# Gated cross-attention block: where the routing of the experts is computed, and on which engine the low part of their product

**Profile.** How to read it: one execution, slowest core, us unless ns; L and a number is a source line. 1 busy time by engine, 2 the same in 40 slices (tenths; PEclk the granted TensorE clock), 3 DMA queues, 4 the chain that set the end, 5 groups by cost and what they waited for, 6 DMA issues and landing times. The chain is left out here.

```text
span 1524.5 us, 25895 instructions
## 1 busy us (share of the span) xinstructions
PE 1364.4 (89%) x9850; PEld 973.8 (64%) x9850; DVE 996.9 (65%) x1781; ACT 834.9 (55%) x1168; POOL 516.2 (34%) x550
## 2 busy tenths in 40 slices
PE   3999999999999999999997569999989999776774
PEld 3747648467485574664853558888878888655552
DVE  4487695885966958769667544444455556559985
ACT  3494783955937739469385223334323333248875
POOL 1031121211321213022200325555535545427765
PEclk9999999999999999999999579999999999998875
DMA  7845908639268185491740553434324352200000
GB/s 216 285 158 181 321 11 288 216 87 316 107 206 303 30 291 189 121 341 48 231 184 1 174 152 96 121 96 121 96 70 124 82 135 72 82 2 8 8 14 28
DMA packets 113284, 213.89 MB, mean 140 GB/s; under 512 B 43736, under 2 KB 82656, under 8 KB 111136
## 3 DMA queue, kind: packets, MB, share of 16 engines
q1 hardware_dynamic: 112256, 209.92, 43.7%
q0 software_dynamic: 928, 2.62, 0.6%
HBM read 147.20 MB, written 65.31 MB: 139 GB/s over the span
## 5 line engine op out<-in xcount | busy, mean ns | idle before, releaser
L572 ACT ACTIVATE probs<-ps 128x1024 f32<-128x1024 f32 (+1 forms) x416 | 413.9, 1028 | 32.9 <-PE ps L464 32.9
L719 DVE TENSOR_SCALAR probs<-probs,prob_max 128x1024 f32<-128x1024 f32 (+1 forms) x416 | 336.0, 821 | 69.7 <-ACT probs L572 64.0
L479 PE MATMUL ps<-probs,vaug 128*32 128x256 f32 (+1 forms) x3328 | 264.2, 391 | 8.9 <-DVE probs L719 8.6
L1196 DVE TENSOR_TENSOR hu<-sg,wb 128x512 f32<-128x512 f32 x96 | 99.3, 1035 | 203.7 <-ACT sg L1069 195.1
L464 PEld LDWEIGHTS ps<-qstk,kstk 64*128 64x128 f32 (+1 forms) x1664 | 120.1, 180 | 165.1 <-ACT probs L572 116.1
L464 PE MATMUL ps<-qstk,kstk 64*128 64x256 f32 (+1 forms) x1664 | 205.4, 326 | 2.5 <-ACT probs L572 2.5
L1241 POOL TENSOR_TENSOR h_lo<-hw,h_hi 128x512 fp32r<-128x512 f32 x96 | 125.6, 1309 | 223.5 <-ACT h_hi L1071 223.5
L1071 ACT CAST h_hi<-hw 128x512 fp32r<-128x512 f32 x96 | 59.6, 621 | 199.9 <-DVE hw L1200 199.9
L540 ACT ACTIVATE ek<-ps 128x256 f32<-128x256 f32 (+1 forms) x104 | 39.9, 384 | 161.6 <-PE ps L384 161.6
L987 PE MATMUL ps<-whi_d,h_hi 128*128 128x256 f32 x392 | 111.9, 286 | 6.2 <-POOL h_lo L1241 6.2
L479 PEld LDWEIGHTS ps<-probs,vaug 128*32 128x32 f32 (+1 forms) x3328 | 66.3, 108 | 72.1 <-DVE probs L719 21.9
(11 more groups left out here) (231 smaller groups left out, 2811.3 us busy)
## 6 DMA issues: line engine op xcount, KB each, us to landing
kstk<-kparts SPq DMA_DIRECT2D x16, 3202.0 KB, 12.3
kparts<-kpart SPq DMA_DIRECT2D x64, 400.5 KB, 5.5
kparts<-kpart SPq DMA_DIRECT2D x64, 400.0 KB, 5.9
wb<-wT_rows SPq DMA_DIRECT2D x34, 384.0 KB, 5.1
ctxT_raw<-ctxT SPq DMA_DIRECT2D x16, 800.5 KB, 8.1
ctx<-ctx SPq DMA_DIRECT2D x8, 1536.0 KB
wb<-wT_rows SPq DMA_DIRECT2D x34, 256.0 KB, 4.7
qstk<-qparts SPq DMA_DIRECT2D x16, 512.0 KB, 4.8
```

Source lines behind the costliest of these rows:

```text
L479: mm = pe.matmul(ps[32 * j:32 * j + 32, c:c + S], vaug[0:n, t, h * VW:h * VW + 32], probs[0:n, u % PROBS, COL[j]:COL[j] + S], start=(t == ...
L572: act.activation(probs[0:n, u % PROBS, :], ps[0:n, c:c + 2 * BANK], ACT.Exp).then_inc(exp_done, 1)
L719: dve.tensor_scalar(probs[0:n, u % PROBS, :], probs[0:n, u % PROBS, :], PROB_MIN, w["prob_max"][0:n, c:c + 1], ALU.max, ALU.min).then_inc( ...
L1196: dve.tensor_tensor(hu[:, :], sg[:, s % 2, :], wb[p][:, s // 2, (s % 2) * BLK:(s % 2 + 1) * BLK], ALU.mult).then_inc(weighted, 1)
```

**Starting point.**

| what | value |
|---|---|
| median of 3 runs | 1526.48 us (1525.27 to 1527.89) |
| profiled execution, its own time | 1526.22 us |
| profiled execution, span | 1524.5 us |
| TensorE (PE) busy | 1364.4 us, 89% |
| VectorE (DVE) busy | 996.9 us, 65% |
| ScalarE (ACT) busy | 834.9 us, 55% |
| GpSimd (POOL) busy | 516.2 us, 34% |

**Reference program.**

```python
x = x + tanh(g_xattn[0]) * L0_xattn(layernorm(x), ctx)     # q, k, v, clipped scores, softmax over 1601 tokens, Wo, layernorm
h = layernorm(x)                                           # first line of layer 2
probs = softmax(h @ router_w.T)
rw, sel = top_k(probs, 8)
rw = rw / sum(rw)
for e in range(32):
    w_e = sum(where(sel == e, rw, 0))
    acc += (silu(h @ w_gate[e]) * (h @ w_up[e])) @ w_down[e] * w_e
x = x + tanh(g_ffn[0]) * acc
...                                                        # linear attention and a quantised feed-forward layer
```

**Modification.**

1. In `attention`, the routing of sequence b-2 (statistics, normalisation, transpose, high and low parts, logits, top 8, weights) is done amid the items of sequence b, for the first six sequences. The parts go to DRAM (`xr_dram`), the weights to `wT_dram`.
2. While the last sequence's scores run, the raw weights of expert group 0, the high and low parts of the first 1024 tokens (`xnT`) and the weight rows of group 0 (`wb0`) are loaded into places of tiles that are through.
3. The experts' loop begins without waiting for the last two sequences. Their closing work and routing (`seam(n)`) are done during its first 24 steps, which are unrolled (SEAM = 2 pairs of groups); they belong to the second half's tokens.
4. The raw weights have one buffer set in place of two; the next group's load waits until the current splits have been read.
5. `h_lo` is computed by VectorE, right behind `hw`, in place of GpSimd.
6. The tail's own weights are loaded during the first steps; `x1` is read back there too.

The list of items is `key 0, key 1, val 0, key 2, ...`, and `n` is the place in it. The bodies of the routing helpers left out here hold the same operations as the routing of before, on 2 or 4 tiles of 128 tokens in place of 16.

```diff
...
+def route_norm(dve, w, e, xn):
+    dve.wait_ge(w["r_rstd"], 2 * e + 2)
+    if e > 0:
+        dve.wait_ge(w["r_turned"], e)
+    for n in range(ST):
+        ins = dve.tensor_scalar(xn[:, n, :], w["dl"][:, n, :], w["r_mv"][:, n, 0:1], w["r_rs"][:, n:n + 1],
+                                ALU.subtract, ALU.mult)
+    ins.then_inc(w["r_xn"], 1)
...
+def route_turn(pe, w, ps, e, i, xn):
+    pe.wait_ge(w["r_xn"], e + 1)
+    for kt in range(KT):
+        for n in range(ST):
+            c = kt * S + n * P
+            mm = pe.transpose(bank_of(ps, i)[:, c:c + P], xn[:, n, kt * P:(kt + 1) * P], w["eye"][:, :])
+    mm.then_inc(w["r_turned"], 1)
...
+def route_low(dve, w, ps, e, i, hi_part, lo_part):
+    dve.wait_ge(w["r_high"], 2 * e + 2)
+    dve.tensor_tensor(lo_part, bank_of(ps, i).rearrange("p (k s) -> p k s", k=KT), hi_part, ALU.subtract).then_inc(w["r_low"], 1)
...
+def route_logits(pe, w, ps, e, i, whole):
+    pe.wait_ge(w["r_low"], e + 1)
+    for n in range(ST):
+        for kt in range(KT):
+            mm = pe.matmul(bank_of(ps, i)[:, n * E:(n + 1) * E], whole[:, kt, n * P:(n + 1) * P], w["rw"][:, kt, :],
+                           start=(kt == 0), stop=(kt == KT - 1))
+    mm.then_inc(w["r_logits"], 1)
...
+def route_select(pe, w, ps, call, i, m):
+    pe.wait_ge(w["top_step"], 9 * call + 9)
+    for n in range(m):
+        mm = pe.transpose(bank_of(ps, i)[0:E, n * P:(n + 1) * P], w["pr"][:, n, :], w["eye"][:, :])
+    mm.then_inc(w["r_sel"], 1)
...
+                def write_routed(e):
+                    sp.wait_ge(w["r_low"], e + 1)
+                    for i in range(PARTS):
+                        sp.dma_start(xr_dram[i, e], w["r_parts"][i][:, :, :].bitcast(F32)).then_inc(w["r_out"], 16)
...
+                    if b >= 2:
+                        write_routed(b - 2)
                     write_keys(b, 1)
+                    if b >= 2:
+                        write_weights(b - 2)
...
-                sp.wait_ge(x1_out, 16 * B)
+                sp.wait_ge(kc_done, B * NT)
+                sp.wait_ge(key_ready, B * 8)
+                expert_weights(sp, a, w["raw"], 0, w["raw_in"])
+                sp.wait_ge(w["r_out"], 32 * (B - 2))
+                for e in range(B // 2):
+                    for i in range(PARTS):
+                        sp.dma_start(w["xnT"][i][0][:, :, e * S:(e + 1) * S].bitcast(F32), xr_dram[i, e]).then_inc(w["xr_in"], 16)
+                sp.wait_ge(w["wT_out"], 16 * (B - 2))
+                routing_rows(sp, w["wb0"], wT_dram, 0, w["wb_in"][0])
...
+                        if b >= 2:
+                            if n == 7:
+                                pe.wait_ge(ot_copied[0], b)
+                                route_turn(pe, w, ps, b - 2, 4, w["r_norm"])
+                            if n == 12:
+                                pe.wait_ge(w["rw_in"], 16)
+                                route_logits(pe, w, ps, b - 2, 4, w["r_whole"])
+                            if n == 21:
+                                pe.wait_ge(w["r_kept"], b - 1)
+                                route_select(pe, w, ps, b - 2, 4, ST)
...
+                        if b >= 2:
+                            if n == 8:
+                                if b > 2:
+                                    act.wait_ge(w["r_out"], 32 * (b - 2))
+                                route_high(act, w, ps, b - 2, 4, w["r_parts"][0][:, :, :], w["r_whole"][:, :, :])
+                            if n == 15:
+                                route_exp(act, w, b - 2, ST)
+                            if n == 22:
+                                route_weights(act, w, ps, b - 2, 4, ST, w["wT"])
...
+                        if b >= 2:
+                            if n == 0:
+                                route_stats(dve, w, b - 2)
+                            if n == 3:
+                                route_norm(dve, w, b - 2, w["r_norm"])
+                            if n == 9:
+                                route_low(dve, w, ps, b - 2, 4, w["r_parts"][0][:, :, :].bitcast(F32), w["r_parts"][1][:, :, :])
+                            if n == 14:
+                                route_keep(dve, w, ps, b - 2, 4, 0, b - 2)
+                                route_shift(dve, w, b - 2, b - 2, ST)
+                            if n == 17:
...
-        xnT_hi = m.sb("e_xnT_hi", [P, KT, TOKENS], F32R)
-        xnT_lo = m.sb("e_xnT_lo", [P, KT, TOKENS], F32R)
...
-        raw = [[m.sb(f"raw_{n}{i}", [P, GW], F32) for n in "gud"] for i in range(2)]
...
+        raw = w["raw"]
...
+                def group(done, n_raw, n_rows, p):
+                    sp.wait_ge(wlo_done, 3 * done + 3)
+                    expert_weights(sp, a, raw, n_raw, raw_in)
+                    if not (isinstance(done, int) and done == 0):
+                        sp.wait_ge(hw_done, PAIR * done)
+                    routing_rows(sp, wb[1 - p], wT_dram, n_rows, wb_in[1 - p])
+
                 sp.dma_start(w["f1_nat"][:, :, :], a["f1T"].rearrange("(k p) f -> p k f", p=P)).then_inc(w["f_in"], 16)
                 sp.dma_start(w["f2_nat"][:, :, :], a["f2T"].rearrange("(r p) d -> p r d", p=P)).then_inc(w["f_in"], 16)
-                sp.dma_start(w["half_bg"][:, :], a["bg1"]).then_inc(w["t_bias_in"], 16)
-                sp.dma_start(w["b2_bc"][:, :], rows_of(a["L1_ffn_b2"])).then_inc(w["t_bias_in"], 16)
-                sp.wait_ge(wT_copied, BLOCKS)
+                for q in range(SEAM):
+                    for p in range(2):
+                        done = 2 * q + p
+                        group(done, done + 1, done + 1, p)
+                        if done == 0:
+                            for e in (4, 5):
+                                for i in range(PARTS):
+                                    sp.dma_start(part(i, e).bitcast(F32), xr_dram[i, e]).then_inc(xr_half, 16)
+                            sp.dma_start(x_all[:, 0:(B - 1) * ST, :],
+                                         x1_dram[0:B - 1].rearrange("b (n p) d -> p (b n) d", p=P)).then_inc(x_in, 16)
+                        if done == 1:
+                            for name in ("wq1", "wg1", "wo1"):
+                                sp.dma_start(w[name][:, :, :], a[name + "T"].rearrange("(k p) j -> p k j", p=P)).then_inc(w["mats_in"], 16)
+                            sp.dma_start(w["half_bg"][:, :], a["bg1"]).then_inc(w["t_bias_in"], 16)
+                            sp.dma_start(w["b2_bc"][:, :], rows_of(a["L1_ffn_b2"])).then_inc(w["t_bias_in"], 16)
+                        if done == 3:
+                            sp.wait_ge(w["x1_out"], 16 * B)
+                            sp.dma_start(x_all[:, (B - 1) * ST:B * ST, :], x1_dram[B - 1].rearrange("(n p) d -> p n d", p=P)
+                                         ).then_inc(x_in, 16)
+                            sp.wait_ge(w["wT_copied"], B - 1)
+                            sp.dma_start(wT_dram[E:2 * E, 2 * S:4 * S], wT[:, :]).then_inc(w["wT_out"], 16)
+                            sp.wait_ge(w["wT_out"], 16 * (B - 1))
...
+                def seam(n):
+                    if n == 3:
+                        route_turn(pe, w, ps, B - 2, SIDE, xn)
+                    if n == 5:
+                        route_logits(pe, w, ps, B - 2, SIDE, whole)
+                    if n == 7:
+                        pe.wait_ge(w["r_kept"], B - 1)
+                        project_out(pe, w, ps, B - 1, SIDE)
+                    if n == 16:
+                        pe.wait_ge(w["delta_read"], B)
+                        route_turn(pe, w, ps, B - 1, SIDE, xn)
+                    if n == 18:
+                        route_logits(pe, w, ps, B - 1, SIDE, whole)
+                    if n == 22:
+                        pe.wait_ge(w["r_kept"], B)
+                        route_select(pe, w, ps, B - 2, SIDE, 2 * ST)
...
+                def seam(n):
+                    if n == 4:
+                        route_high(act, w, ps, B - 2, SIDE, part(0, B - 2), whole[:, :, :])
+                    if n == 17:
+                        route_high(act, w, ps, B - 1, SIDE, part(0, B - 1), whole[:, :, :])
+                    if n == 20:
+                        route_exp(act, w, B - 2, 2 * ST)
+                    if n == 23:
+                        route_weights(act, w, ps, B - 2, SIDE, 2 * ST, wT)
...
+                def seam(n):
+                    last = B - 1
+                    if n == 0:
+                        route_stats(dve, w, B - 2)
+                        head_sums(dve, w, ps, last, 1, 1)
+                    if n == 1:
+                        route_norm(dve, w, B - 2, xn)
+                    if 1 <= n <= 4:
+                        head_outputs(dve, w, last, 1, 2 * n - 2)
+                        head_outputs(dve, w, last, 1, 2 * n - 1)
+                    if n == 4:
+                        route_low(dve, w, ps, B - 2, SIDE, part(0, B - 2).bitcast(F32), part(1, B - 2))
+                    if n == 5:
+                        head_outputs(dve, w, last, 1, RPIECES)
```

(132 more changed lines are left out.)

620 lines of the change are left out of this document (270 added, 350 removed).

**Predicted.** TensorE was taken to bound both stages, but not the seam between them. 65 saved less 12, 5.5, 6 and 9 gave 32.5 us, raised to 36 for idle time: 1490 us, between 1474 and 1508.

**Outcome.** Change in run time: -2.9%.

| what | before | after |
|---|---|---|
| median | 1527.12 us (1525.27 to 1527.89, 4 runs) | 1482.3 us (1482.07 to 1485.79, 4 runs) |
| ratio of the times | | 0.9714, 95% interval 0.9696 to 0.9731 |
| profiled execution, its own time | 1526.22 us | 1485.79 us |
| profiled execution, span | 1524.5 us | 1483.8 us |
| PE, DVE, ACT, POOL busy | 1364.4, 996.9, 834.9, 516.2 us | 1351.4, 1051.1, 833.3, 385.2 us |

The changed kernel is 2.9% faster. The profiled execution is the slowest of its four, so its trace accounts for 40.7 us of gain where the medians differ by 44.8.

What follows compares the result with a forecast made beforehand.

Steps and rivals of the forecast that it cites:

- The main cause: Between attention and experts: shortening the 69 us gap saves 61 us, plus 4 us of slow first steps.
- The routing in the attention: Six later attention batches: moved routing costs 9 us of TensorE at full clock, and VectorE's extra work 1 us each.
- The work amid the first steps: First expert steps: 3 us of routing, 5.5 of projection, 3 and 4 of late weights, 2 of slow clock.
- The last projection: Last sequence's projection, moved into the expert steps: adds 5.5 us of TensorE time there.
- The 3 us of waiting for the second group's weights: Start of the expert loop: with one raw set, weights issued over 4.5 us land 5.7 later, costing 3 us.
- The slow clock: Around the late weight loads in the experts: 2 us lost to slow clock.
- The other late load: Expert group behind the last routing: with one raw set its weights come late, costing 4 us.
- TensorE stays the limit, so it gives nothing: Expert steps: low part on VectorE adds 0.7 us to a 4.2 us step and frees GpSimd, for no gain.
- the 3.5 us credited to idle time: Whole sum: part of the added work should fall into idle time, so a gain of 36 us, not 32.5.
- The way to the slower side: Expert groups: ScalarE waits 4 us in each of 14, attention loses 18 us; near 1535 us, slower 0.04.

**Why the prediction held in its sum, and where it missed.**

The prediction was 1490 us, between 1474 and 1508, and faster with 0.93; the measured median is 1482.3. The range held it, and the gain of 45 us is larger than the 36 that was named.

**The main cause.** Between the two stages TensorE was idle or at half clock most of the time, while the last sequence was closed, all tokens were routed and the first weights were loaded: 78.4 us from the last attention copy to the first weighted product. After the change it is 12.5 us. That is 65.9 us, and the prediction had 65. Two runs show parts of it: with the first group's data loaded at the start of the experts' stage and not before, the kernel took 1499.3 us (15 more by the ratios, 9.1 of them at the seam and 6.7 in the first group, where the next loads queue behind); with the last sequence closed ahead of the first step it took 1498.9 us (16 more; 23.5 at the seam, less 6 to 8 that the steps then no longer pay). The remaining 33 us, for the routing moved away, follow by subtraction and not from a run.

**The routing in the attention: 15 us forecast, 14.0 measured** (2.3 us in each of five sequences and 2.7 in one). The forecast was 9 us of TensorE's own time and 1 us a sequence of delays by VectorE. The first part came as forecast, at about 1.5 us a sequence for transposes, logits and selection. With the transposes and logits done twice, each sequence took 1.34 us more, close to their length. Beyond the products 0.8 us a sequence is left; no run shows whose they are. Another 1.2 us came ahead of the first sequence's copy, and what makes them was not tried.

**The work amid the first steps: 17.5 us forecast, 14.0 measured.** The forecast was 3 us of routing, 5.5 of projection, 3 and 4 of waiting for weights and 2 of slow clock. The last projection was put at its length in the trace before, where it ran at a mean granted clock of 0.67; amid the steps it took 3.6 at full clock. The 3 us of waiting for the second group's weights did not occur: they landed as ScalarE came to them. The slow clock did occur, but ahead of the first weighted product, inside the 12.5 us. The other late load was real: one wait of 3.4 us, forecast at 4. With the queue's write of the last routing weights moved two groups later that wait was gone and the fifth group took 25.4 us, not 29.0 (26.5 to 27.5 in four other kernels that keep the queue's order). The fourth group is 3.6 us longer too, also with the last sequence closed ahead of the steps; the last tokens' routing is finished in it, and TensorE waits 1.15 us there for their weights. What was not forecast is a delay by VectorE: its operations for the last two sequences run beside GpSimd's splits and take up to three times as long (the two that normalise a sequence took 2.3 us there and 0.7 with GpSimd free). The first group took 26.9 us, and 25.3 with these two and the closing work done ahead of it; how much of that is the meeting with GpSimd is not shown.

**The step that failed: "TensorE stays the limit, so it gives nothing"**, said of the low part on VectorE. It does give something: in the kernel before, that move alone took the time to 0.9971 of it (0.9961 to 0.9982), 4 us. The steady groups of the first half did stay at 25.4 us. But in the second half VectorE also quantises weights in the fourth step of every group, and in the kernel before each of the three operations met GpSimd: the first and the last took 1.3 and 1.9 us, where they take 0.48 and 0.43 alone. VectorE came late to the next step, the low part on GpSimd took another 1.3 us, and TensorE waited 0.35 us for it in each of these groups. With the low part on VectorE the wait was gone and the groups went from 26.06 to 25.82 us, 1.9 us in all. In the same profile the break between the halves lost 1.8 and the first group 0.7; that these belong to the move is not shown. The row that the prediction used, 194.64 us of 195 busy, was of the first half only. With the low part put back on GpSimd in the changed kernel, each of these groups took 25.93 us, not 25.68, and the wait for it was there again, at 0.34 us. The 0.13 us between that and the 26.06 of the kernel before belong to some other part of the change. In each meeting VectorE's operation ended 0.29 us after GpSimd's. The Trainium skill, in "SBUF — State Buffer", section "SBUF: two separate sides", says that VectorE, in a mode that uses two ports or with two inputs in SBUF, and GpSimd contend for one shared pair of SBUF ports, and that the one that starts first holds the pair for its whole instruction while the other waits; the trace agrees, at 0.48 against 1.30 us for the same operation.

**The sum.** Its terms add up to 32.5 us; the 36 that was named held some 3.5 us more for work that would fall into idle time, with no row behind it. The trace covers 40.7 us of a gain of 44.8, which is 8.2 more than 32.5: 0.9 at the seam, 1.0 in the sequences less the 1.2 ahead of them, 3.5 amid the first steps, and 4.0 behind them (3.5 to the last weighted product, 0.5 in the tail), where the prediction had nothing. So the 3.5 us credited to idle time brought the forecast closer by luck; in the attention, doubled products were paid in full. What the untraced runs did otherwise is not known.

**The way to the slower side** that was named, a wait for raw weights in each group because there is one set of buffers, did not come: steady groups take 25.4 us with one set as with two.

**What to carry to other kernels.**

Between two stages that each keep TensorE busy, count every microsecond ahead of the next stage's first product at full price, and the same work amid the steps at TensorE's own time for it; here closing a sequence cost 23.5 us ahead and 6 to 8 amid. Read a stage's limit in each of its stretches, also the one that carries a side task, before calling an engine's relief worthless. When buffers are loaded just in time, look for waits in the queue that stand ahead of the next load: one of them cost up to 3.6 us, while the single buffer set cost nothing in the steady groups.

**What the runs showed of the hardware that was not expected.**

The clock is at half after a short idle stretch. Behind 7.4 us of idle time TensorE's first expert products started 0.43 us apart, which is half speed (1.2 GHz), and 0.23 us apart from about 850 on, 4 us after the first. The trace before had it too: the last projection, behind 6.0 us of idle time, took 5.5 us at a mean granted clock of 0.67, and the same 16 products took 3.6 us amid the steps at 1.00.

The clock also differs between executions of equal work. The last stage is the same in all the kernels, but took 203.8 us in the profiled run before and 207.7 in that of the kernel before with the low part on VectorE. The hundred microseconds behind the last `hw` in each (busy time of PE, PEld, DVE, ACT, POOL; granted clock, DMA share, GB/s):

```profile
1320.70:1420.70 100.00, 67.45 (x339) 49.17 (x338) 75.95 (x195) 57.35 (x84) 50.38 (x89) 0.86 0.06 19
```

```profile
1316.90:1416.90 100.00, 70.37 (x324) 51.38 (x322) 73.45 (x188) 53.94 (x80) 46.83 (x85) 0.80 0.06 19
```

The granted clock is 0.86 in one and 0.80 in the other. Runs of that one kernel fall at 1522 to 1524 us with a mean clock of 0.948, and at 1526.3 and 1526.8 with 0.943 and 0.944. So 4 us of a single profile's span can go with the clock in a stage that nobody changed; the stretches between common events are what tells of the edit.
